# A second level of Strassen's scheme around the second FFN product: 49 block products where there were 56

## What was changed

FFN2 gets an outer level of the same scheme: the contraction is split in two (even and odd positions of 32 pairs), the tokens in two and the output columns in two, and seven jobs j of 16 positions, each an inner Strassen product on 4 tiles, replace 2 x 32 positions on 8 tiles. That is 7 x 16 x 4 x 7 = 3136 matmuls of 128x512 where 2 x 32 x 8 x 7 = 3584 were. Units number 70, with 4 or 8 positions each. For the outer level:

- W1's four outer sums (T1 to T4) are made in attention: GpSimd's queue loads pieces of W1 (`tq_load`), VectorE subtracts (`dve_tq`, 64 times 4 operations on 128x512 f16), and they go to HBM (`t_sp`). Four of the seven jobs then load f16 sums in place of f32 weights.
- G's outer sums are made in FFN1, once for each pair of units (`f1_gouter`, `f1_ginner`), and one store for each pair writes 14 x 5 blocks of 128x128 for each partition set (7 outer blocks of G for 4 formerly).
- W1's inner sums are made by pairs of positions (`f2_wsum`), 56 pairs for 64 positions.
- Two sets of accumulators hold the seven jobs' results; partial results are copied or added between them, one goes through HBM (`v_sp`).

The diff, cut to its core (memory addresses, semaphore names and the plain loads of A are left out):

```diff
...
+SLOT = {(0, 0): 0, (1, 0): 1, (0, 1): 2, (1, 1): 3}
+OS1, OS2, OS4 = 4, 5, 6
+JOBS = [(0, (0, 0)), (2, (1, 0)), (OS2, "T2"), (OS1, "T1"), (OS4, (1, 1)),
+        (1, "T3"), (3, "T4")]
+TPIECE = {"T1": 0, "T3": 1, "T4": 2, "T2": 3}
+NJ = len(JOBS)
+JSET = [0, 1, 0, 1, 1, 1, 0]
+JOUT = {1: (0, 0), 4: (0, 1), 5: (1, 1), 6: (1, 0)}
+
+
+
 F2U = []
 
 
-def visits(op, group, p0, p1):
-    F2U.extend((op, t, p0, p1 - p0) for t in group)
...
+for _j in range(NJ):
+    visits(_j, (2, 3), 0, 4)
+    visits(_j, (0, 1), 0, 8)
+    visits(_j, (2, 3), 4, 12)
+    visits(_j, (0, 1), 8, 16)
+    visits(_j, (2, 3), 12, 16)
 NU1, NU2 = 64, len(F2U)
-NPOS = 64
-F2_FIRST = [min(u for u, (o, t, p, n) in enumerate(F2U) if p <= q < p + n)
-            for q in range(NPOS)]
...
+W1_LOAD = table((q, F2_LAST[q - NW1]) for q in range(NW1, NPOS))
+
+
+
+W1S_MID, W1S_LATE = {}, {}
+for _j in range(NJ):
+    _o, _b = 10 * _j, 8 * _j
+    if _j == 0:
+        W1S_MID[2], W1S_MID[3] = [4], [5]
+    else:
+        W1S_MID[_o], W1S_MID[_o + 1] = [_b + 2], [_b + 3]
+        W1S_MID[_o + 2], W1S_MID[_o + 3] = [_b + 4], [_b + 5]
+    W1S_MID[_o + 5] = [_b + 6, _b + 7]
+    if _j + 1 < NJ:
+        W1S_LATE[_o + 6], W1S_MID[_o + 7] = [_b + 8], [_b + 9]
...
+def tkey(n):
+
+    return 34 + (11 * n) // 4
+
+
+T_TQ = table((n, 4 * tkey(n + 1) - 1) for n in range(64))
...
-    g_sp = dram_tmp("g_sp", [8 * 128, 32 * 640], F16)
+    g_sp = dram_tmp("g_sp", [7 * 4 * 128, 16 * 640], F16)
+    t_sp = dram_tmp("t_sp", [4 * 16 * 128, 2048], F16)
+    v_sp = dram_tmp("v_sp", [4 * 128, 2048], F32)
...
+    tq = [at(f"tq{j}", [128, 2048], F16, 202752 + 4096 * j) for j in range(2)]
...
+    gq = [at("gq0", [128, 7 * 1280], F16, 194560),
+          at("gq1", [128, 7 * 1280], F16, 63488)]
...
+    w1r = [at("w1r0", [128, 8 * 3584], F16, 131072),
+           at("w1r1", [128, 2 * 3584], F16, 188416),
+           at("w1r2", [128, 2 * 3584], F16, 65536)]
+    eset = [[at(f"e{k}{j}", [128, 2048], F32, 32768 * k + 8192 * j)
+             for j in range(4)] for k in range(2)]
+    qa = [at(f"qa{j}", [128, 512], F32, o)
+          for j, o in enumerate((108544, 110592, 112640, 96256))]
...
+        def store_g(s, p):
+            tp, q = divmod(p, 16)
+            s.wait_ge(fs["sGsum"], 6 * (p + 1))
+            s.dma_start(
+                gs[tp][:, :, q * 640:(q + 1) * 640],
+                gq[p % 2][:, :].rearrange("p (s c) -> p s c", s=14)
+            ).then_inc(fs["sGst0" if p % 2 == 0 else "sGst1"], 16)
...
+        def add_v(g, t):
+            g.dma_start(eset[1][t][:], v_sp[t * 128:(t + 1) * 128, :],
+                        accum_op=OP.add).then_inc(sVY[t], 16)
...
+            if j == 3:
+                s.dma_start(v_sp[t * 128:(t + 1) * 128, :], eset[1][t][:]
+                            ).then_inc(sOut[t], 16)
+            else:
+                h, op = JOUT[j]
+                s.dma_start(ypart(ov, op, h, t), etile(j, t)
+                            ).then_inc(sOut[t], 16)
 
         def load_w1(g, pos):
-            g.dma_start(w1blk(pos, 0, 4), w1_l[pos * 128:(pos + 1) * 128, :]
-                        ).then_inc(sW1L[pos % NW1], 16)
+            j, q = divmod(pos, 16)
+            b = JOBS[j][1]
+            if isinstance(b, str):
+                r = (TPIECE[b] * 16 + q) * 128
+                src = t_sp[r:r + 128, :]
+            else:
+                kap, op = b
+                r = (op * 32 + 2 * q + kap) * 128
+                src = w1_l[r:r + 128, :]
+            g.dma_start(w1blk(pos, 0, 4), src).then_inc(sW1L[pos % NW1], 16)
+
+        def tq_load(g, n):
+            q, c = divmod(n, 4)
+            if n >= 2:
+                g.wait_ge(sTs[n % 2], 16 * (n // 2))
+            for k in range(2):
+                g.dma_start(
+                    tq[n % 2][:, k * 1024:(k + 1) * 1024].rearrange(
+                        "p (o c) -> p o c", o=2),
+                    w1v[q][:, k, :, c * 512:(c + 1) * 512]
+                ).then_inc(sTl[n % 2], 16)
+
+        def tq_store(g, n):
+            q, c = divmod(n, 4)
+            g.wait_ge(fs["sTq"], 4 * n + 4)
+            g.dma_start(tv[q][:, :, c * 512:(c + 1) * 512],
+                        tq[n % 2][:, :].rearrange("p (t c) -> p t c", t=4)
+                        ).then_inc(sTs[n % 2], 16)
+
+        def dve_tq(v, n):
+            w = tq[n % 2]
+            b11, b12, b21, b22 = (w[:, 512 * i:512 * i + 512] for i in range(4))
+            v.wait_ge(sTl[n % 2], 32 * (n // 2 + 1))
+            v.tensor_sub(b11, b12, b11).then_inc(fs["sTq"], 1)
+            v.wait_ge(fs["sTq"], 4 * n + 1)
+            v.tensor_sub(b12, b22, b12).then_inc(fs["sTq"], 1)
+            v.wait_ge(fs["sTq"], 4 * n + 2)
+            v.tensor_sub(b22, b22, b11).then_inc(fs["sTq"], 1)
+            v.wait_ge(fs["sTq"], 4 * n + 3)
+            v.tensor_sub(b21, b21, b22).then_inc(fs["sTq"], 1)
...
-            tn.wait_ge(fs["sW1S"], 4 * (p0 + nk))
+            tn.wait_ge(fs["sW1S"], 2 * (p0 + nk))
...
-        def f1_gsum(v, u):
-            v.wait_ge(fs["sF1A"], 5 * u + 5)
-            v.tensor_add(gblk(u, S1), gblk(u, A21), gblk(u, A22)
+        def f1_gouter(v, p, part):
+            a11, a12, a21, a22 = (gslot(p, SLOT[x]) for x in (
+                (0, 0), (0, 1), (1, 0), (1, 1)))
+            s1, s2, s4 = (gslot(p, x) for x in (OS1, OS2, OS4))
+            n = 6 * p
+            if part == 0:
+                v.wait_ge(fs["sF1A"], 5 * (2 * p + 1) + 5)
+                v.tensor_add(s1, a21, a22).then_inc(fs["sGsum"], 1)
+            elif part == 1:
+                v.wait_ge(fs["sGsum"], n + 1)
+                v.tensor_sub(a21, a11, a21).then_inc(fs["sGsum"], 1)
+            elif part == 2:
+                v.tensor_sub(s2, s1, a11).then_inc(fs["sGsum"], 1)
+            else:
+                v.wait_ge(fs["sGsum"], n + 3)
+                v.tensor_sub(s4, a12, s2).then_inc(fs["sGsum"], 1)
+
+        def f1_ginner(v, p):
+            v.wait_ge(fs["sGsum"], 6 * p + 4)
+            v.tensor_add(gin(p, 4), gin(p, 2), gin(p, 3)
                          ).then_inc(fs["sGsum"], 1)
-            v.tensor_sub(gblk(u, S3), gblk(u, A11), gblk(u, A21)
+            v.wait_ge(fs["sGsum"], 6 * p + 5)
+            v.tensor_sub(gin(p, 2), gin(p, 0), gin(p, 2)
                          ).then_inc(fs["sGsum"], 1)
...
-        def f2_wsum(v, pos):
-            n = 4 * pos
-            v.wait_ge(sW1L[pos % NW1], 16 * (pos // NW1 + 1))
-            v.tensor_sub(w1blk(pos, T1), w1blk(pos, B12), w1blk(pos, B11)
-                         ).then_inc(fs["sW1S"], 1)
-            v.tensor_sub(w1blk(pos, T3), w1blk(pos, B22), w1blk(pos, B12)
-                         ).then_inc(fs["sW1S"], 1)
+        def f2_wsum(v, pair):
+            n = 4 * pair
+            for pos in (2 * pair, 2 * pair + 1):
+                v.wait_ge(sW1L[pos % NW1], 16 * (pos // NW1 + 1))
+            b11, b12, b21, b22, t1, t2, t4 = (w1pair(pair, x) for x in (
+                B11, B12, B21, B22, T1, T2, T4))
+            v.tensor_sub(t1, b12, b11).then_inc(fs["sW1S"], 1)
+            v.tensor_sub(b12, b22, b12).then_inc(fs["sW1S"], 1)
             v.wait_ge(fs["sW1S"], n + 1)
-            v.tensor_sub(w1blk(pos, T2), w1blk(pos, B22), w1blk(pos, T1)
-                         ).then_inc(fs["sW1S"], 1)
+            v.tensor_sub(t2, b22, t1).then_inc(fs["sW1S"], 1)
             v.wait_ge(fs["sW1S"], n + 3)
-            v.tensor_sub(w1blk(pos, T4), w1blk(pos, B21), w1blk(pos, T2)
-                         ).then_inc(fs["sW1S"], 1)
+            v.tensor_sub(t4, b21, t2).then_inc(fs["sW1S"], 1)
...
+        def f2_put(v, u, j, t, acc, src):
+            first = u == F2_VIS[j, t][0]
+            c = eacc(JSET[j], t, acc)
+            if not first or j in (2, 4, 6):
+                return v.tensor_add(c, c, src)
+            if j == 0:
+                h = 512 * (acc % 2)
+                return v.tensor_add(c, bt[:, h:h + 512], src)
+            if j in (1, 3):
+                return v.tensor_add(c, eacc(0, t, acc), src)
+            return v.tensor_copy(c, src)
+
+        def f2_final(v, u, j, t):
+            n = FIN[j, t]
+            k = JSET[j]
+            halves = eset[k][t][:, :].rearrange("p (h o) -> p h o", h=2)
+            c = halves[:, :, 512:1024]
+            v.wait_ge(fs["sF2E"], 5 * u + 5)
+            v.tensor_tensor(c, c, qa[t][:, :].unsqueeze(1).broadcast_to(
+                [128, 2, 512]), OP.add).then_inc(fs["sFin"], 1)
+            if j == 3:
+                v.wait_ge(fs["sFin"], n - 1)
+                v.tensor_tensor(halves, halves, bt[:, :].unsqueeze(1
+                                ).broadcast_to([128, 2, 1024]), OP.add
+                                ).then_inc(fs["sFin"], 1)
+            if j == 5:
+                v.wait_ge(fs["sFin"], n - 1)
+                v.tensor_add(eset[0][t][:], eset[0][t][:], eset[1][t][:]
+                             ).then_inc(fs["sFin"], 1)
 
         def f2_evac(v, u):
-            op, t8, p0, nk = F2U[u]
```

(178 more changed lines are left out.)

154 lines of the change are left out of this document (82 added, 72 removed).

## The program it belongs to

```python
x = x + _L0_attn_ref(_layernorm(x, axis=-1), Wq, Wk, Wv, Wo)     # sliding-window attention
x = x + _L0_ffn_ref(_layernorm(x, axis=-1), W0, bias0, W1, bias1)

def _L0_ffn_ref(x, W0, bias0, W1, bias1):
    X = x.reshape(-1, H).astype(jnp.float16)                      # H = 2048
    D = jnp.dot(X.astype(jnp.float32), W0.T) + bias0              # N = 8192
    D = jax.nn.gelu(D, approximate=False).astype(jnp.float16)
    E = jnp.dot(D.astype(jnp.float32), W1.T) + bias1              # the product that is changed
    return E.astype(jnp.float16).reshape(B, L, H)
```

## Where the time went without the edit

| what | value |
|---|---|
| median of 3 runs | 2802.5 us |
| profiled execution | 2794.57 us, span 2793.0 us |
| TensorE busy | 2729.1 us, 98% of the span |
| VectorE busy | 1562.9 us, 56% |
| ScalarE busy | 1014.6 us, 36% |
| granted TensorE clock, core medians of the two dies | 0.996 and 0.997 |
| DMA | 420.71 MB, mean 151 GB/s |

### One profiled run, no edit

The page is one execution under the profiler, slowest core; times in us unless marked ns, Lnnn a source line. Parts: engine busy times, 40 slices in busy tenths (PEclk is TensorE's granted clock), DMA queues, the critical chain, the costliest instruction groups (busy, mean ns, idle before and its releaser), DMA issues.

```text
span 2793.0 us, 45301 instructions; the slowest of 8 cores (2771.4 to 2793.0 us)
## 1 busy us (share of the span) xinstructions
PE 2729.1 (98%) x15362; PEld 1428.2 (51%) x15362; DVE 1562.9 (56%) x2989; ACT 1014.6 (36%) x1822; POOL 153.9 (6%) x272
## 2 busy tenths in 40 slices
PE   5899999999999999999999999999999999999999
PEld 3566666666666654444444444444444444444444
DVE  5755555555555554454555655565555556655455
ACT  5856556565565642222222222222211111111111
POOL 1100000000000000000000000000000000010000
PEclk9999999999999999999999999999999999999999
DMA  9472625525344798997777666777469677977665
GB/s 248 141 124 51 92 53 86 93 46 92 60 78 103 136 194 225 234 235 168 156 155 154 140 139 145 163 160 164 127 174 224 162 182 191 241 175 197 168 171 177
DMA packets 280609, 420.71 MB, mean 151 GB/s; under 512 B 182592, under 2 KB 223552, under 8 KB 259392
## 3 DMA queue, kind: packets, MB, share of 16 engines
q0 software_dynamic: 40384, 176.18, 33.3%
q1 hardware_dynamic: 235648, 224.86, 30.0%
q10 hardware_dynamic: 4352, 16.78, 1.9%
HBM read 417.75 MB, written 92.27 MB: 183 GB/s over the span
## 4 chain that ended last, share of the span: by engine, by line
PE 86%; DMA 7%; DVE 2%; SPq 2%; issue 1%; ACT 1%; DVEq 0%; POOL 0%; ACTq 0%; POOLq 0%
PE pk L792 26%; PE pk L836 23%; PE pk L361 15%; PE pk L353 9%; PE ptr L836 4%; PE pk L385 3%; DMA l_sp<-lnb 3%; PE pk L434 3%; DMA pt<-pb 2%; SPq L691 1%; DMA xb<-x_ctx 1%; PE pk L406 1%; PE pk L409 1%; DMA yb<-x_ctx 1%; DMA y_sp<-yb 1%
## 5 line engine op out<-in xcount | busy, mean ns | idle before, releaser
L792 PE MATMUL pk<-xop,w0r 128*128 128x512 f16 x2048 | 475.4, 380 | 4.9 <-ACT ts L1199 4.9
L836 PE MATMUL pk<-w1s,aq 128*128 128x512 f16 x2048 | 465.7, 379 | 0.0
L792 PE MATMUL pk<-xop,w0s 128*128 128x512 f16 x1536 | 363.6, 380 | 0.0
L792 PEld LDWEIGHTS pk<-xop,w0r 128*128 128x128 f16 x2048 | 200.6, 98 | 248.0 <-issue 7.5
L836 PEld LDWEIGHTS pk<-w1s,aq 128*128 128x128 f16 x2048 | 200.4, 98 | 241.6 <-issue 0.3
L519 ACT ACTIVATE pb<-pk,sm 128x512 f16<-128x512 f32 x256 | 175.7, 686 | 196.7 <-DVE sm L601 196.0
L836 PE MATMUL pk<-w1s,as 128*128 128x512 f16 x1024 | 244.5, 379 | 1.7 <-DVE as L925 1.7
L792 PEld LDWEIGHTS pk<-xop,w0s 128*128 128x128 f16 x1536 | 150.6, 98 | 182.1 <-issue 1.6
L385 PE MATMUL pk<-wo,oT 128*128 128x512 f16 x1024 | 227.5, 383 | 2.2 <-DVE yb L629 2.2
L498 ACT ACTIVATE pb<-pb,sm 128x512 f16<-128x512 f16 x256 | 184.9, 722 | 105.0 <-DVE sm L607 104.9
L601 DVE TENSOR_REDUCE sm<-pk 128x1 f32<-128x512 f32 x256 | 177.2, 692 | 27.4 <-DVE pk L596 1.4
(11 more groups left out here) (100 smaller groups left out, 3449.9 us busy)
## 6 DMA issues: line engine op xcount, KB each, us to landing
w0r<-w_l POOLq DMA_DIRECT2D x64, 1024.0 KB, 13.3
aq<-g_sp SPq DMA_DIRECT2D x40, 1280.0 KB, 8.5
g_sp<-gst SPq DMA_DIRECT2D x64, 640.0 KB, 5.3
w1s<-w_l POOLq DMA_DIRECT2D x64, 512.0 KB, 11.0
aq<-g_sp SPq DMA_DIRECT2D x32, 960.0 KB, 6.9
xb<-x_ctx POOLq DMA_DIRECT2D x16, 1024.0 KB, 9.6
yb<-x_ctx SPq DMA_DIRECT2D x16, 1024.0 KB, 7.4
y_sp<-yb SPq DMA_DIRECT2D x16, 1024.0 KB, 11.3
```

Source lines behind the costliest of these rows:

```text
L792: ins = tn.matmul(bank(u, which), lhs[:, k, :], xblk(tp, rhs_blk)[:, k * 512:(k + 1) * 512], start=(first and k == 0), stop=(k == 7), skip ...
L836: ins = tn.matmul(f2_bank(u, which), alhs(u, lblk, k), w1blk(p0 + k, bblk), start=(first and k == 0), stop=(last and k == nk - 1), skip_gr ...
```

## Timing with the edit

Run time went up by 10.9%.

| | before | after |
|---|---|---|
| median | 2802.1 us | 3114.4 us |
| profiled execution | 2794.6 us | 3093.1 us |
| ratio | | 1.109 (95% interval 1.101 to 1.117) |
| granted TensorE clock, medians of the dies | 0.996, 0.997 | 0.948, 0.952 |

The change made the kernel 11% slower. Each median is over four executions, one of which was slow, with one die at a lower clock (3334.6 us before, 3404.6 us after), and the ratio leaves these out. The page of the kernel after: span, engines, two DMA queues (packets, MB, share of the 16 engines' time), the chain of waits by engine and line, and DMA issues (KB each, median us from issue to landing).

The account below looks back on a forecast made before the run. TensorE was taken to bound FFN2; 96.7 us of matmuls saved gave 2706 us, and 31 us of added waits and costs made 2737 us, range 2706 to 2785 (faster by over 2%: 0.62; within 2%: 0.34; slower: 0.04).

Parts of the forecast that it names:

- The matmuls saved, 97 us: FFN2, on TensorE: 448 matmuls fewer at 0.2158 us each, all on the path that sets the end, save 96.7 us.
- step 4: FFN2, DMA: 174 MB in 677 us, engines over 90% busy, so bursts at each job's start land late: 10 us more.
- Attention, 8 us: Attention: VectorE gets 107 us of subtractions and waits in order for W1's pieces behind the QKV weights: 8 us.
- step 3: FFN2, VectorE: 516 us of work in 677, with 1 to 3 us of waits for each of seven jobs: 10 us.
- FFN1 and the way into FFN2, 3 us: FFN1, with a larger last store of G ahead of FFN2: costs 3 us.
- The strongest way to the other side: VectorE blocked about 10 us at each of six attention weight loads, FFN2 DMA-bound (about 60 us): near 2830 us.

## Review

### Why the prediction was wrong

The change forms sums of blocks of W1 (the second FFN's weights) in attention: 64 pieces are loaded, subtracted on VectorE and stored. FFN2 then runs as seven jobs with fewer matmuls. The prediction forecast 2737 us, 2% faster, in a range up to 2785; measured were 3114 us, 11% slower. The sum had five steps.

1. **The matmuls saved, 97 us.** The count was right: FFN2 has 3136 instead of 3584, at 0.2158 us each. But the saving was not reached: FFN2 took 798 us from first to last product where it took 774, as the waits of step 4 took more than was saved.

2. **Attention, 8 us. This is the step that failed and the main cause of the outcome.** The output projection, attention's last part, began 276 us later (990 to 1266 us, medians of the cores), and without the loads, subtractions and stores of W1's pieces it began at 1013 us. The prediction named VectorE's subtractions (107 us of work beside a nearly full TensorE) and a wait behind the QKV weights, and put 8 us for both. It made a sum of the DMA traffic for FFN2 but none for attention, where 64 pieces add 101 MB in short strips (67 MB of f32 read, cast to f16, and 34 MB of f16 stored). The DMA share, the mean busy share of the 16 DMA engines, went from 0.42 to 1.01 between 500 and 900 us, at 126 GB/s. How the 276 us are made up, as differences between kernels that each have one thing more: 23 us without any pieces (GpSimd's order sends the output projection's loads late and in a burst, by the trace), 33 us for VectorE's subtractions, 66 us for the same pieces moved as whole rows, 154 us for moving them as strips of 2 KB loaded and 1 KB stored. In another order the parts would differ: the transfers without the subtractions cost 201 us.

   Two things turn traffic into time. The transposes of probabilities, which the change did not touch, landed after 9.3 us instead of 2.5. And with two buffers, and each load ahead of the last store in GpSimd's order, one store was in flight at a time: 11.5 us to land plus 2 us of issuing made 13 to 14 us for a piece where the schedule had 11.8. VectorE waited 201 us for such pieces, TensorE's scores 181 us for VectorE. With VectorE freed and all transfers kept, the last Q projection came 192 us earlier on core 3, but the output projection's weights stood behind the pieces in the same queue and TensorE waited 117 us for them, so that the kernel still took 3086 us.

3. **VectorE in FFN2, 10 us of waits.** Its work was sized well: 516 us forecast, 487 us busy. On core 3 TensorE waited some 64 us for VectorE in FFN2. How much of that is VectorE's load was not isolated; in the chain of waits ahead of these places stand DMAs that VectorE waits for in order.

4. **DMA in FFN2, 10 us. Missed in size.** The volume was near (174 MB forecast, 165 MB measured between 2310 and 3080 us), but the DMA engines were busy for 0.75 of that time where over 90% was forecast, so the average over the stage says little of the waits. FFN2 without pieces took 792 us against 677 us of matmuls: 115 us where the prediction had 20 us of waits with step 3. With all W1 loads in f16 it took 27 us less, and without the transfers between jobs 3, 4 and 5 (a partial result stored and added back, an output stored, y added) it took 51 us less. The trace speaks for order and not for bandwidth, though these runs change the bytes too: VectorE waits for a store before the next job may write its accumulators, ScalarE waits for the accumulating load of y in front of its copies (it landed after 38.7 us in the chain), and a W1 load issued behind it landed after 29.8 us, where the median is 9.2.

5. **FFN1 and the way into FFN2, 3 us.** FFN1 took 773 us before and 778 after (medians), although VectorE does more there; on core 5 it took 809 us, where ScalarE waited 39 us for one of the larger stores of G and TensorE 27 us for ScalarE. The last store of G, ahead of FFN2, stands in the chain with 19.6 us where it had 3.6, so the 3 us were low; how much of it reached the end was not isolated.

The strongest way to the other side was named rightly in kind (VectorE blocked in attention by late pieces, FFN2 held up by DMA), but its price was 60 us and 60 us, because pieces were taken to be late only behind six weight loads. It was at every piece, since the pieces could not keep their own pace.

One cost stood in no step: the clock that TensorE is granted after waits. In the kernel after, TensorE waited 3.9 us for VectorE ahead of 2414 us. The next eight matmuls took 3.56 us at a granted clock of 0.52, close to the lower level of 1.2 GHz, and the eight behind them 1.73 us at 1.00, 2.4 GHz:

```profile
2414.18 3.56 PE pk L960 x8
2417.74 1.73 PE ptr L960 x8
```

The granted clock of core 3 was 0.91 between 500 and 900 us and 0.943 over its whole span, against 1.00 and 0.994 before. In FFN2 its TensorE was busy for 708 us with work that takes 677 at the pace of the kernel before: 31 us of FFN2's loss are clock, not waiting.

### What to carry to other kernels

Before moving work into a stage where an engine seems to have room, add up the DMA time of that stage by queue with the strip length of the new transfers, not only the engine's busy time: here a stage with a DMA share of 0.42 lost 276 us to the pieces in short strips, and with whole rows still 122 us. For a prefetch stream with n buffers, compute its own pace (landing of a store plus issue, divided by how many can be in flight) and compare it with the pace at which its user, in order, will wait for it; a stream that falls behind stops the engine, and all that stands behind it in the queue. And where a scheme passes accumulators from job to job, each store or accumulating load that an in-order engine waits for can come onto the path, whatever the mean bandwidth.

### What the runs showed of the hardware that was not expected

- The same bytes in whole rows (8 KB of f32 in, 4 KB of f16 out for each partition) instead of strips of 2 KB and 1 KB: the store landed after 7.5 instead of 11.5 us, and the output projection began 154 us earlier. The run also has one load instruction for a piece in place of two.
- Traffic in GpSimd's queue slowed transposes in SyncE's queue nearly fourfold (2.5 to 9.3 us), although that queue moved less than before (19.8 against 27.2 MB between 300 and 900 us). With the subtractions alone they landed after 2.5 us, with the transfers alone after 8.1 us (core 3). By the Trainium skill, page "DMA: Bandwidth & Descriptors", section "Issuing engines are not separate DMA queues", all of them share the same 16 engines; the trace agrees.
- In the changed kernel a load of W1 with a cast from f32 (1 MB read, 512 KB written) landed after 17.9 us (median), a load of the same 512 KB in f16 after 9.2 us. The cast alone is not the reason for 17.9: the same casting loads landed after 11.0 us in the kernel before.
